# Folding the first layer norm's scale into the normalised tile, and re-timing the side work of the first expert tiles

**Profile.** The page is one execution under the profiler, slowest core; times in us unless marked ns, Lnnn a source line. Parts: engine busy times, 40 slices in busy tenths (PEclk is TensorE's granted clock), DMA queues, the critical chain, the costliest instruction groups (busy, mean ns, idle before and its releaser), DMA issues.

```text
span 270.0 us, 5433 instructions
## 1 busy us (share of the span) xinstructions
PE 245.6 (91%) x1484; PEld 209.1 (77%) x1484; DVE 167.5 (62%) x621; ACT 147.5 (55%) x307; POOL 166.9 (62%) x165
## 2 busy tenths in 40 slices
PE   1999879999999998998998999999999999999920
PEld 1867657777778775997978999999999999999910
DVE  4559997987778896987757444544544454444410
ACT  3486667798988846443344544544454454445420
POOL 1248898869677547276326745777787765766440
PEclk9999997999999999999999999999999999999995
DMA  6999999497997435536445648588788985976563
GB/s 203 383 392 397 400 406 384 164 354 213 396 320 253 175 104 161 194 88 153 51 65 96 170 96 154 95 161 154 156 161 153 162 159 97 167 144 138 78 81 39
DMA packets 25950, 52.08 MB, mean 193 GB/s; under 512 B 5248, under 2 KB 5376, under 8 KB 25920
## 3 DMA queue, kind: packets, MB, share of 16 engines
q0 software_dynamic: 8304, 19.83, 39.9%
q1 hardware_dynamic: 13008, 23.50, 24.7%
q10 hardware_dynamic: 4608, 8.39, 8.2%
HBM read 33.81 MB, written 17.89 MB: 191 GB/s over the span
## 4 chain that ended last, share of the span: by engine, by line
PE 74%; DVE 11%; DMA 6%; issue 3%; ACT 2%; POOL 1%; ACTq 0%; POOLq 0%; DVEq 0%
PE S L1359 9%; PE S L1360 9%; PE S L1363 9%; PE PO L1216 7%; PE A L1349 6%; PE S L1205 5%; PE PL L1233 4%; PE PO L1380 3%; PE PO L1384 3%; PE PO L1385 3%; PE PO L1382 3%; PE PO L1381 3%; PE S L1370 3%; DMA out<-X 3%; DMA X<-in_x 3%
## 5 line engine op out<-in xcount | busy, mean ns | idle before, releaser
L1359 PE MATMUL S<-WGh,XTh 128*128 x144 | 51.7, 359 | 0.9 <-ACT XTh L627 0.9
L1360 PE MATMUL S<-WGl,XTh 128*128 x144 | 48.6, 338 | 0.0
L531 POOL DMA_INDIRECT out<-YT,IXI x19 | 30.3, 1595 | 15.1 <-issue 6.5
L464 POOL DMA_INDIRECT XG<-x2s,IXG x30 | 29.6, 986 | 15.5 <-ACT YT L648 5.6
L634 ACT ACTIVATE SG<-S 128x192 f32<-128x192 f32 x36 | 11.9, 331 | 49.5 <-PE S L1363 46.4
L1093 DVE TENSOR_TENSOR H<-SG,S 128x192 f32<-128x192 f32 x36 | 12.7, 354 | 37.6 <-ACT SG L634 32.3
L422 POOL TENSOR_TENSOR rs<-mv,CS 128x1 f32<-128x1 f32 x32 | 18.5, 579 | 24.8 <-DVE mv L742 24.7
L1216 PE MATMUL PO<-CX,PT 128*128 128x512 f32 x64 | 32.4, 630 | 1.5 <-ACT PT L582 1.5
L1363 PE MATMUL S<-WGh,XTl 128*128 x144 | 30.9, 335 | 0.0
L1205 PE MATMUL S<-CT,XLT 128*128 128x256 f32 x128 | 30.5, 381 | 0.0
L1086 DVE TENSOR_TENSOR XTl<-A,XTh 128x512 fp32r<-128x512 f32 x37 | 25.5, 689 | 6.7 <-ACT XTh L627 4.6
(11 more groups left out here) (178 smaller groups left out, 554.1 us busy)
## 6 DMA issues: line engine op xcount, KB each, us to landing
WGl<-in_wgu SPq DMA_DIRECT2D x24, 256.0 KB, 7.7
X<-in_x SPq DMA_DIRECT2D x16, 256.0 KB, 5.7
CT<-in_ctxt SPq DMA_DIRECT2D x8, 512.0 KB, 7.1
CX<-in_ctxn SPq DMA_DIRECT2D x8, 512.0 KB, 5.6
out<-X ACTq DMA_DIRECT2D x16, 256.0 KB, 5.2
x2s<-Y ACTq DMA_DIRECT2D x16, 256.0 KB, 5.3
WD1l<-in_wd SPq DMA_DIRECT2D x8, 256.0 KB, 7.9
WS<-in_wd SPq DMA_DIRECT2D x6, 256.0 KB, 7.2
```

The costliest lines, as they stand in the source:

```text
L464: pool.indirect_dma_start(out=XG[:, xg(j), :], out_offset=None, in_=rows, in_offset=bass.IndirectOffsetOnAxis(ap=at, axis=0))\
L531: pool.indirect_dma_start(out=out, out_offset=bass.IndirectOffsetOnAxis(ap=to, axis=0), in_=yt(j), in_offset=None, compute_op=ALU.add)\
L1359: pe.matmul(o, XTh[:, j % 2, c, :], WGh[:, bass.ds(e, 1), c, :], start=(c == 0), stop=False)
L1360: pe.matmul(o, XTh[:, j % 2, c, :], WGl[:, bass.ds(e, 1), c, :], start=False, stop=False)
```

**Timings so far.**

| what | us |
|---|---|
| median time of 3 runs | 272.89 |
| the profiled execution's own time | 271.92 |
| its span | 270.0 |
| PE busy | 245.6 (91%) |
| DVE busy | 167.5 (62%) |
| ACT busy | 147.5 (55%) |
| POOL busy | 166.9 (62%) |
| one power on POOL (L422), 32 of them | 0.579 each |
| one low part of a weight on POOL (L439) | 1.324 each |

**Reference program.**

```python
x = x + jnp.tanh(g_xattn[0]) * _L0_xattn_ref(_layernorm(x, axis=-1), ctx_2048, mask_BxS2_bk0)
x = x + jnp.tanh(g_ffn[0]) * _L0_ffn_ref(_layernorm(x, axis=-1), L0_ffn_w_router, L0_ffn_w_gate, L0_ffn_w_up, L0_ffn_w_down)

def _layernorm(x, axis=-1, eps=1e-05):
    m = jnp.mean(x, axis=axis, keepdims=True)
    v = jnp.var(x, axis=axis, keepdims=True)
    return (x - m) / jnp.sqrt(v + eps)

def _L0_xattn_ref(hidden_states, memory_tokens, memory_mask):
    scores = jnp.einsum('bsd,bmd->bsm', hidden_states, memory_tokens) / sqrt(D)
    scores = jnp.where(memory_mask[:, None, :], scores, -1e30)
    attn = jax.nn.softmax(scores, axis=-1)
    readout = jnp.einsum('bsm,bmd->bsd', attn, memory_tokens)
    ...
def _L0_ffn_ref(x, w_router, w_gate, w_up, w_down):
    probs = jax.nn.softmax(xt @ w_router.T, axis=-1)
    top_v, top_i = jax.lax.top_k(probs, 2)
    top_v = top_v / jnp.sum(top_v, axis=-1, keepdims=True)
    ...
    act = jax.nn.silu(g) * u
    out = jnp.einsum('tei,ehi,te->th', act, w_down, comb)
```

**Patch.** The tile of the first layer norm is now made whole on ACT, (x - mean) / deviation, with a bias -mean/deviation that DVE works out; the exponential and the maximum lose their factor. POOL no longer works out the bias of the second norm: DVE does, for all tiles. The routing of batch 5 gets its exponential from ACT in place of POOL. The load of the SiLU table, the evictions, the transposes and router products of tiles 13 to 15 and the side steps around the first expert tiles are put in other places, and the first four tiles have fewer side steps.

```diff
-DB = 5
+DB = 6
-SIDES = [(4, 6, 8), (4, 4, 4), (3, 3, 4), (2, 2, 3), (2, 2, 2), (2, 2, 3), (1, 3, 4), (2, 1, 4)] + [(0, 0, 0)] * 31
+SIDES = [(2, 2, 5), (2, 2, 3), (1, 1, 2), (1, 1, 2), (2, 2, 2), (2, 2, 3), (1, 3, 4), (2, 1, 4)] + [(0, 0, 0)] * 31
@@ gpsimd
-            def second(k):
-                rstd(mv2, k, rs2, s_st2, s_rs2)
-                pool.wait_ge(s_rs2, k + 1)
-                pool.tensor_scalar(nb2[:, k:k + 1], mv2[:, k, 0:1], rs2[:, k:k + 1], -1.0, ALU.mult, ALU.mult)\
-                    .then_inc(s_nb2, 1)
-                last[0] = (s_nb2, k + 1)
...
                 if 0 <= s - 3:
-                    second(s - 3)
+                    rstd(mv2, s - 3, rs2, s_st2, s_rs2)
...
-            second(15)
-            odds(5)
+            rstd(mv2, 15, rs2, s_st2, s_rs2)
+            odds(6)
...
-                    if j == 0:
-                        odds(6)
-                    if j == 2:
+                    if j == 1:
                         odds(7)
@@ scalar
-                act.activation(XLT[:, k % 2, :, :], A0[:, :].rearrange("p (k c) -> p k c", k=KC), ACT.Copy, scale=-SCALE)\
+                act.activation(XLT[:, k % 2, :, :], A0[:, :].rearrange("p (k c) -> p k c", k=KC), ACT.Copy, scale=SCALE)\
...
-                act.activation(P[:, k % 2, :], SC[k % 2][:, 0:S], ACT.Exp, bias=nmx[:, k:k + 1], scale=rs1[:, k:k + 1],
+                act.activation(P[:, k % 2, :], SC[k % 2][:, 0:S], ACT.Exp, bias=nmx[:, k:k + 1],
...
             def xln(k):
-                act.wait_ge(s_st1, k + 1)
+                act.wait_ge(s_nb1, k + 1)
                 if k:
                     act.wait_ge(s_t1, k)
-                act.activation(XL[:, :], X[:, k % NXT, :], ACT.Identity, bias=mv1[:, k, 0:1], scale=-1.0)\
-                    .then_inc(s_xl, 1)
+                act.activation(XL[:, :], X[:, k % NXT, :], ACT.Identity, bias=nb1[:, k:k + 1],
+                               scale=rs1[:, k:k + 1]).then_inc(s_xl, 1)
...
-            act.activation(rsum[:, 0:1], rinv[:, 0:1], ACT.Silu)
             evp(15)
             ev2(13)
             store_y2(13)
+            weigh(5)
+            act.activation(rsum[:, 0:1], rinv[:, 0:1], ACT.Silu)
             store_x2(14)
-            xhi(0)
             x2ln(14)
             store_y2(14)
+            xhi(0)
+            ev2(14)
...
-                    if j < 2:
-                        ev2(14 + j)
+                    if j == 0:
+                        ev2(15)
@@ vector
+            def nbias(mv, rs, nb, k, s_in, s_out):
+                dve.wait_ge(s_in, k + 1)
+                dve.tensor_scalar(nb[:, k:k + 1], mv[:, k, 0:1], rs[:, k:k + 1], -1.0, ALU.mult, ALU.mult)\
+                    .then_inc(s_out, 1)
+                yield
+
             def rowmax(k):
                 dve.wait_ge(s_sc, k + 1)
-                n = mark(dve.reduce_max(nmx[:, k:k + 1], SC[k % 2][:, 0:S], AX.X, negate=True))
-                yield
-                need(n)
-                dve.wait_ge(s_rs1, k + 1)
-                dve.tensor_scalar(nmx[:, k:k + 1], nmx[:, k:k + 1], rs1[:, k:k + 1], None, ALU.mult).then_inc(s_mx, 1)
+                dve.reduce_max(nmx[:, k:k + 1], SC[k % 2][:, 0:S], AX.X, negate=True).then_inc(s_mx, 1)
                 yield
                 yield
...
             link(dve.tensor_scalar(mbf, mrow[:, :], 1e30, -1e30, ALU.mult, ALU.add))
+            for _ in nbias(mv1, rs1, nb1, 0, s_rs1, s_nb1):
+                pass
...
                 if s + 2 < NTK:
                     main.append(st1(s + 2))
+                if 0 <= s - 3 < NTK:
+                    main.append(nbias(mv2, rs2, nb2, s - 3, s_rs2, s_nb2))
                 if 0 <= s - 1 < NTK:
                     main.append(rowmax(s - 1))
...
+                if s + 2 < NTK:
+                    main.append(nbias(mv1, rs1, nb1, s + 2, s_rs1, s_nb1))
                 if 0 <= s - 1 < NTK:
                     main.append(norm(s - 1))
...
-            weave(x2(14), False)
-            for _ in x2(15):
-                pass
-            xlo(0)
-            side.append(taken())
-            steps(7)
-            side += [top2(6), slots(5), coefs(5),
-                     braid(slots(6), queue(top2(7), coefs(6), coefs(7))),
+            weave(queue(x2(14), nbias(mv2, rs2, nb2, 14, s_rs2, s_nb2)), False)
+            side += [coefs(5), top2(6), taken()]
+            weave(queue(x2(15), nbias(mv2, rs2, nb2, 15, s_rs2, s_nb2), first_xlo()), 2)
+            side += [slots(5), coefs(6),
+                     braid(slots(6), queue(top2(7), coefs(7))),
                      braid(slots(7), left()), last_tiles()]
@@ tensor
             pv(15)
+            rt(13)
             pe.wait_ge(s_ixe, 1)
             pe.wait_ge(s_eje, 1)
             pe.wait_ge(s_inc, 1)
             tx(0)
+            t2(14)
...
                     if j == 0:
-                        rt(13)
-                        t2(14)
-                    if j == 1:
                         t2(15)
                         rt(14)
+                        cum(5)
...
                     if j == 4:
                         cum(7)
+                    if j == 5:
                         tab(6)
...
-                    if j == 2:
+                    if j == 1:
                         rt(15)
...
                     if j == 0:
-                        cum(5)
                         tab(4)
```

More of the change, by code:

```diff
@@ L95, in flamingo @@
         rs2 = sb("rs2", [128, 16])
+        nb1 = sb("nb1", [128, 16])
         nb2 = sb("nb2", [128, 16])
@@ L221, in flamingo @@
         s_xl = sem("s_xl")
+        s_nb1 = sem("s_nb1")
         s_nb2 = sem("s_nb2")
@@ L505, in _ @@
             gather(2)
-            second(14)
+            rstd(mv2, 14, rs2, s_st2, s_rs2)
             stored(13)
             gather(3)
-            second(15)
-            odds(5)
+            rstd(mv2, 15, rs2, s_st2, s_rs2)
+            odds(6)
             stored(14, 15)
@@ L961, in _ @@
             dve.tensor_scalar(gv[:, 8:9], ident[0:B, 0:1], gt[:, 1:2], None, ALU.mult).then_inc(s_gv, 1)
-            for _ in st1(1):
+            for _ in queue(st1(1), nbias(mv1, rs1, nb1, 1, s_rs1, s_nb1)):
                 pass
@@ L1145, in steps, with first_xlo @@
                         side.pop(0)
+            def first_xlo():
+                xlo(0)
+                yield
             side += [slots(4)]
-            weave(x2(14), False)
-            for _ in x2(15):
-                pass
-            xlo(0)
-            side.append(taken())
-            steps(7)
-            side += [top2(6), slots(5), coefs(5),
-                     braid(slots(6), queue(top2(7), coefs(6), coefs(7))),
+            weave(queue(x2(14), nbias(mv2, rs2, nb2, 14, s_rs2, s_nb2)), False)
[3 more added lines that the diff above has]
+                     braid(slots(6), queue(top2(7), coefs(7))),
                      braid(slots(7), left()), last_tiles()]
```

**Forecast.** TensorE was taken as the bound, busy 245.6 of 270.0 us. The terms gave 272.9 - 2.0 + 0.8 + 0.4 = 272.1 us; the forecast was 271.7 us, as lighter side steps may help a little more, range 267.5 to 275.5 us.

**After the run.** New time over old: 1.0089, so slower.

The change made the kernel slightly slower: 274.24 us (median of 20 runs, 272.27 to 276.65) against 272.33 us before (20 runs), a ratio of 1.0089 with a 95% interval of 1.0059 to 1.0117. Ratios and intervals here compare fast runs only, without those over 1.5% above the fastest of their kernel, so they need not be the quotient of the medians (1.0070 here). The profiled execution took 273.31 us, its span is 271.5 us (before: 271.92 and 270.0).

What follows compares the result with a forecast made beforehand.

Steps and rivals of the forecast that it cites:

- the strongest way to the slower side: Pipelined steps: DVE waits for POOL's power behind weights, maximum 0.5 us later in 13 steps, 279 us; slower by over 2%: 0.10.
- the sum: Whole kernel: 272.9 - 2.0 (border) + 0.8 (start) + 0.4 (steps) = 272.1 us, nearly no change.
- the net 0.2 us a step costs there: From 20 to 40 us, DVE nearly full: two small operations more, one less, some 0.7 us over four steps.
- my rival: DVE's in-order waits for POOL's power hold up the maximum 0.5 us in 13 steps: 279 us; slower by over 2%: 0.10.
- about 2 of the 3.0 us: Border of the two stages: moved work and shorter side-step lists recover about 2 of TensorE's 3.0 us of waits.
- POOL, relieved of one small operation a step, gives part of it back: Steps from 20 to 40 us: POOL's relief returns part of DVE's some 0.7 us, leaving 0.4 in the sum.
- About 1 us at the start: First tile: POOL's power and DVE's bias come ahead, about 1 us, of which 0.23 returns at the first maximum.
- The steady experts: TensorE busy from 160 to 200 us without a gap; gains only from idle time, so none there.

Runs made afterwards that it cites:

- the fold alone: Kernel before with only the first norm's deviation and bias put into the tile, no factor in maximum and exponential: 276.65 us, ratio 1.0182.

**Why the prediction was wrong.**

I forecast 271.7 us, a little faster, and it came out 274.24 us: inside the range, but 0.9% slower than before, beyond the interval and on the other side.

- **The main cause** is that DVE, which works its list in order, now works out the first norm's bias and for it waits for POOL's power, while POOL works off weights. I had named this wait as the strongest way to the slower side and left it out of the sum. In the kernel after DVE's waits for POOL's powers are 6.5 us in all, six of them and up to 2.0 us long. With the first norm's bias worked out on POOL, so that DVE waits for no first-norm power, the otherwise unchanged kernel took 273.06 us, ratio 1.0017 (0.9981 to 1.0052) in place of 1.0089 (1.0059 to 1.0117). With the fold alone the kernel took 276.65 us, 1.018, and with POOL's two powers of a step ahead of the weights' second and third low parts, nothing else changed, 272.44 us, 1.003. Not separated is how much the wait does and how much DVE's and POOL's work on weights, which the same edits make overlap more or less: DVE's part of it took 12.8 us in the kernel after, 11.8 us with the first bias on POOL, 15.7 us with the fold alone and 11.8 us with the powers first on it. Among kernels with 12.5 to 13.3 us of it, those with 5.7 to 6.8 us of waits have ratios of 1.007 to 1.013, those with at most 0.4 us 1.000 to 1.004.
- **The failed step** is "the net 0.2 us a step costs there", which with POOL's relief made 0.4 us of the sum: the added operations were priced by their own 0.2 us. The fold with the second bias on DVE, and the border as before, has a ratio of 1.0091, 2.5 us, of which a late first tile alone makes 0.2 us, so the steps cost about 2.3 us. DVE was no busier from 20 to 40 us than before (19.03 us, 19.29 before). What the added operation costs is what it waits for: a power behind two low parts of 1.3 us, and everything that stands behind it in DVE's list. That is not the maximum, as my rival had it: the first bias stands behind the maximum, and holds up the reciprocal, the sum with x and the top two. I had priced the rival at 6.5 us at the end; DVE did wait 6.5 us, but its waits for the exponential and the product with the context shrank from 8.2 to 2.4 us, TensorE's waits on the top two grew by 1.0 us only (2.0 to 3.0, and they are 3.0 without the fold too), and the medians differ by 1.9 us.
- **The second failed step** is "about 2 of the 3.0 us" at the border of the stages. In one execution each the two waits that I named shrank, for the first expert tile's high part from 0.9 to 0.7 us and for the product on DVE from 1.1 to 0.7 us, the 1.0 us that the profile puts down to issue went, and a new wait of 0.6 us came, for the second norm of tile 14, which ACT makes behind the load of the SiLU table (1.28 us). In the profiled execution the granted clock then fell to 0.50 (1.2 GHz of 2.4) from 112 to 114 us, after these two waits of 0.6 and 0.7 us, and TensorE's busy time between the last score and the eighth expert tile grew from 41.95 to 43.42 us. Over the runs no gain is left: fold and second bias on DVE with the old border have 1.0091, the change 1.0089, and the change without the fold, in which the border, the second bias and batch 5's exponential are the change's, was slower than before, 1.0043 (1.0004 to 1.0082). With the order of tiles 14 and 15 at the border put back, the rest of the change kept, the kernel took 275.38 us, ratio 1.0129 (1.0086 to 1.0173), so the new order there isn't what made the change slower.
- **"POOL, relieved of one small operation a step, gives part of it back"** was right in kind and too small in size. Fold alone 1.018, fold with the second bias on DVE 1.009: half of the loss, 2.3 us in the medians (276.65 and 274.37), and not part of 0.7 us. The bias moved away had stood ahead of the power that DVE waits for.
- **"About 1 us at the start"**, 0.8 us in the sum: the size at the start was right, 5.57 to 6.66 us, but it hardly reaches the end. With nothing but that delay the kernel took 272.73 us, ratio 1.0007 (0.9975 to 1.0039), and tile 0 put back to the old form gained nothing on the change (274.18 us).
- **The granted clock** had no term. Over all its executions its mean is 0.974 for the change and 0.981 to 0.983 for the kernel before, in each of the three sets timed beside the experiments. At 0.985 the kernel before took 270.8 to 271.2 us there (seven executions) and the change 272.3 and 272.4 us. By this about 1.2 us of the loss is there at the same clock and the rest comes with the lower one, an estimate from these few executions. What lowers the clock over the runs was not traced.
- **The steady experts**: right, nothing was to be won or lost there. From the eighth tile on both kernels take 127 us.

So of the sum 2.0 us were credited at the border and didn't come, about 1.9 us were missing at the steps, and some 0.6 us too many stood at the head.

What stays open: how the loss splits between the wait and the weight work; what makes 1.0043 (1.0004 to 1.0082) of the change without the fold, which isn't divided further; and all of the effect of the powers first on the whole change. There DVE's weight work rose from 12.8 to 15.6 us, as it fell together with POOL's, and the kernel got slower, 276.47 us.

**What to carry to other kernels.**

An operation added to an engine that works in order is to be priced by the wait for its last operand and by what stands behind it, not by its duration alone: before moving a bias, look in the other engine's list at what stands ahead of its producer, here two operations of 1.3 us ahead of a power of 0.58 us. Put a small consumer on the engine that makes its operand, or put the producer ahead of bulk work that nobody waits for, and then look again at what now overlaps. A delay at the very start is to be followed to the end before it is charged one for one.

**What the runs showed of the hardware.**

DVE's rounding of a 128x512 fp32 tile took 0.41 to 0.42 us alone (at 48.83 us in the kernel after) or beside POOL's one-column power, and up to 1.50 us beside POOL's subtraction of two such tiles. One such pair, from the timelines of DVE and of POOL with the powers first on the whole change (start us, us, what):

```profile
35.30 1.50 DVE L782 CAST WGh<-WGl 128x512 fp32r<-128x512 f32 x1
```

```profile
35.12 1.41 POOL L433 TENSOR_TENSOR WGl<-WGl,WGh 128x512 fp32r<-128x512 f32 x1
```

The copy starts 0.18 us behind POOL's subtraction and ends at 36.80 us, 0.27 us after it (36.53 us): it reads as if it had stood still until POOL was nearly done. Moving POOL's powers by a few places changed DVE's busy time on the weights by 2.8 us, from 12.8 to 15.6 us, and on the fold alone by 3.9 us the other way, from 15.7 to 11.8 us. The Trainium skill, "SBUF — State Buffer", section "SBUF: two separate sides", says that GpSimd and some VectorE instructions share a pair of ports under an exclusive lock, which the one that starts first keeps for its whole instruction. These rows agree with that rule.

TensorE starts slowly for a while that differs from kernel to kernel: the eight matmuls of the first score took 1.89 us with the fold alone, 2.08 us before, 2.33 us after and 3.39 us with tile 0 in the old form, where the later ones take 1.89 us; the granted clock of the windows' rows is 1.00 there all the same. So in single traces the start says little: in that last kernel the first transpose was 1.2 us earlier than after the change and the second score 0.8 us later. The Trainium skill, "TensorE: Matmul & The Clock Gate", section "What's actually happening", says that the number of slow matmuls at the start varies between runs of one kernel; the spread above agrees, though here it is between kernels.

The times of the change go with its mean granted clock: the three executions at 0.984 and 0.985 took 272.3 to 272.5 us, the six at 0.964 to 0.967 took 275.3 to 276.0 us.
